# A fused attention and mixture-of-experts layer on one core: order of the setup and of POOL's row writes

## The chip, the cores and the metric

The kernel runs on one core of a Trainium2 chip. The time is device time in microseconds (us), the median of several executions. Engines are called PE (TensorE matmul; PEld is its weight load), DVE (VectorE), ACT (ScalarE), POOL (GpSimd) and SP (SyncE, which here only issues DMAs). A name followed by q is that engine's sequencer.

## What is computed

x is 32 sequences of 256 tokens of 128 numbers. Attention has 8 query heads in 2 groups, with keys and values of rank 32. Then two layer norms, a mixing product, a router that picks 2 of 8 experts for each token, and a last norm:

```python
x = layernorm(x + attention(x, wq, wk_down, wv_down, wk_up, wv_up, wo))
n = layer_norm(x, g1, be1)
x = x + n + (n @ mix_w + mix_b)
n = layer_norm(x, g2, be2)
probs = softmax(n @ router_w); topw, topi = top_k(probs, 2)
h = silu(einsum('td,edf->tef', n, w1) + b1)
y = einsum('tef,efd->ted', h, w2) + b2
x = layernorm(x + einsum('te,ted->td', combine(topw, topi), y))
```

## The kernel before

**Setup.** SP loads the weights. PE transposes wq and the up-projections, and folds them: the keys' up-projection into wq (tile absq, L673, scaled by DVE at L1207), the values' into wo (wvo, L679), the norms' gains and biases into the mixing and router weights (L684 to L686 on PE, L1193 to L1213 on DVE). A row of semaphores (w_in, const_ready, set_pe, set_act, set_dve) orders this; all of it is done before the attention part starts on PE.

**Attention part.** One step works on one sequence ("batch" b) with 32 steps, pipelined: in step b the engines do scores of b and b + 1, values of b, the output projection of b - 2, the first norm of b - 3 and the second of b - 4. `in_fours` writes the steps -2 to 11 out, loops over 12 to 27 in groups of four, and writes 28 to 31 out again. The router works on pairs of batches; DVE's 27 small operations of a pair (`ROUTE`) are spread over the steps. Each engine has its own program, in a fixed order; semaphores join them.

**POOL's step** (L554): centring (L565, tile cen), the sum x12 (L569), the first roots (L536 to L540, tile rs), x1 (L576), x1c (L579), the second roots of the batch before (L545 to L552: r, mr, nb), and row writes (L530): indirect DMAs that put the normed rows of a pair into the experts' queues in HBM, eight per pair (2 choices x 4 tiles). The rows come from rows_all in steps written out, and in the loop from stage, a copy (L519) that `fetch` makes; in steps written out `fetch` only counts a semaphore up. A pair's rows are written in an even step (2 before the second roots and 3 behind) and the odd one after it (2 and 1), four pairs behind.

**Tail.** After step 31 the remaining norms, routing and row writes follow in an order written out by hand (L604 to L619 on POOL; DVE L1498 to L1538). When all rows are written, SP loads blocks of 256 rows (L442) and the experts' part starts: 71 blocks, PE bound. The last part sums and norms.

The lines that the steps below touch: L372 to L383 and L419 to L423 (SP's loads and pad writes), L659 to L688 (PE's setup), L758 (x to columns), L768 and L778 (keys and queries), L702 to L712 (scores), L1020 to L1026 (ACT's setup), L1191 to L1214 (DVE's setup), L1221 (maxima), L1256 (logits, wants r), L590 and L596 (the tail's roots).

Of the kernel before, what the change touches and what calls it, by code (L numbers as in the profile page):

```python
# [10 lines left out]
ALU = mybir.AluOpType  # L11
# [3 lines left out]
P = 128  # L15
# [3 lines left out]
HEADS = 8  # L19
GROUPS = 2  # L20
# [61 lines left out]
def build(nc, x, wq, wk_down, wv_down, wk_up, wv_up, wo, g1, be1, mix_w, mix_b, g2, be2, router_w, w1, b1, w2, b2, out):  # L82
# [21 lines left out]
    with ExitStack() as ctx:  # L104
# [202 lines left out]
        SET_DVE = 17  # L307
# [63 lines left out]
        def _(sp):  # L371
# [5 lines left out]
            sp.dma_start(wo_sb[:], wo.rearrange("(h k) d -> k h d", h=HEADS)).then_inc(w_in[1], 16)  # L377
            sp.dma_start(vec_sb[0:32, :], b1.rearrange("e (f p) -> (e f) p", p=P)).then_inc(w_in[2], 16)
            for n, v in enumerate((g1, be1, g2, be2)):
                sp.dma_start(vec_sb[32 + n:33 + n, :], v.rearrange("(a d) -> a d", a=1)).then_inc(w_in[2], 16)  # L380
            sp.dma_start(mix_sb[:], mix_w).then_inc(w_in[2], 16)
            sp.dma_start(mixb_bc[:], mix_b.partition_broadcast(P)).then_inc(w_in[2], 16)
            sp.dma_start(rw_sb[:], router_w).then_inc(w_in[2], 16)  # L383

            def step(i):
                c, p = i.shift(3), i.shift(3).parity
                if c.exists():
                    wait(sp, xt_done, c.n(1, -1))
                    sp.dma_start(xq[:, p], x_t[dyn(c)]).then_inc(xq_in[p], 16)
                c = i.shift(-1)  # L390
# [18 lines left out]
                if isinstance(i.group, int) and 2 <= i.off < 2 + EXPERTS:  # L409
                    e = i.off - 2  # L410
                    sp.dma_start(w1_sb[:, e], w1[e]).then_inc(w_in[3], 16)
                    sp.dma_start(w2_sb[:, e], w2[e].rearrange("(f p) d -> p f d", p=P)).then_inc(w_in[4], 16)
                    sp.dma_start(b2_bc[:, e], b2[e].partition_broadcast(P)).then_inc(w_in[4], 16)

            def dyn(c):
                return c.n(1)


            sp.wait_ge(const_ready, CONSTS)  # L419
            for n in range(EXPERTS):  # L420
                sp.dma_start(queue_d[SPARE + n * BLOCK:SPARE + (n + 1) * BLOCK, :].rearrange("(m p) d -> p m d", p=P),
                             pad_rows[:]).then_inc(pads_sent, 16)
# [43 lines left out]
        def _(pool):  # L466
# [187 lines left out]
        def _(pe):  # L654
# [5 lines left out]
            pe.wait_ge(const_ready, CONSTS)  # L660
# [7 lines left out]
            pe.wait_ge(w_in[2], 16 * 8)  # L668
            tr(bank[3][:, 0:36], vec_sb[:], ident[0:36, 0:36]).then_inc(set_pe, 1)

            pe.wait_ge(set_act, 2)
            for h in range(HEADS):
                ins = mm(bank[4][:, h * LAT:(h + 1) * LAT], wqT[:, h, :], upT[:, 0, :], start=True, stop=True)  # L673
            ins.then_inc(set_pe, 1)

            pe.wait_ge(w_in[1], 16)
            for h in range(HEADS):
                g, r = divmod(h, REP)
                ins = mm(bank[5][LAT * r:LAT * (r + 1), g * P:(g + 1) * P], upT[:, 1, :], wo_sb[:, h, :],  # L679
                         start=True, stop=True)  # L680
            ins.then_inc(set_pe, 1)

            pe.wait_ge(set_dve, 12)
            mm(bank[6][:, P + EXPERTS:P + 2 * EXPERTS], average[:], rg[:], start=True, stop=True)  # L684
            mm(bank[6][:, 0:P], bcol[:, 0, :], mix_sb[:], start=True, stop=True)
            mm(bank[6][:, P:P + EXPERTS], bcol[:, 1, :], rw_sb[:], start=True, stop=True).then_inc(set_pe, 1)  # L686
            pe.wait_ge(set_act, 3)
            pe.wait_ge(set_dve, SET_DVE)  # L688

# [327 lines left out]
        def _(act):  # L1017
# [6 lines left out]
            act.wait_ge(set_pe, 5)  # L1024
            cp(wvo[:].rearrange("p g k -> p (g k)"), bank[5][:, 0:2 * P]).then_inc(set_act, 1)
            act.wait_ge(set_dve, SET_DVE)  # L1026

# [34 lines left out]
            def step(b):  # L1062
# [26 lines left out]
                if d.exists():  # L1089
# [4 lines left out]
                    ins.then_inc(z2_done, 1)  # L1094

# [85 lines left out]
        def _(dve):  # L1181
# [15 lines left out]

# [5 lines left out]
            link(v.tensor_scalar(bcol[:, 1, :], bcol[:, 1, :], vecT[:, 35:36], None, ALU.mult))  # L1203

            link(v.tensor_copy(wk_rep[:], wkv_sb[:, 0].unsqueeze(2).broadcast_to([P, GROUPS, REP, LAT])))
            dve.wait_ge(set_pe, 4)
            link(v.tensor_scalar(absq[:].rearrange("p h l -> p (h l)"), bank[4][:, 0:HEADS * LAT], SCALE, None, ALU.mult))  # L1207
            dve.wait_ge(set_pe, 6)
            v.tensor_tensor(c1[:], bank[6][:, 0:P], mixb_bc[:], ALU.add)
            link(v.tensor_copy(rb[:], bank[6][:, P:P + EXPERTS]))  # L1210
            link(v.tensor_tensor(rgc[:], rg[:], bank[6][:, P + EXPERTS:P + 2 * EXPERTS], ALU.subtract))
            link(v.memset(keep[:, :, 0:1], 0.0))
            link(v.tensor_copy(base, region[:]))  # L1213
            assert links[0] == SET_DVE, links[0]  # L1214
# [158 lines left out]
            def step(b):  # L1373
# [19 lines left out]
                else:  # L1393
                    route(b.shift(1).pair_shift(-3), 0, 2)

# [276 lines left out]
```

## Time and profile before

| what | us |
|---|---|
| median of 3 runs (817.17 to 818.77) | 817.37 |
| profiled execution, its own time | 820.94 |
| its span | 818.9 |
| PE, DVE, ACT, POOL busy | 693.3, 618.4, 520.1, 480.6 |
| attention part with its tail ends (last row write) | about 503 |

The span is what the profiler sees between the first and the last instruction; the rest of the execution's time lies around it. Busy shares are averages over parts with different limits.

### The profile page before, as it was taken

What the parts mean: (1) busy time and instruction counts of PE and PEld (TensorE: products, weight loads), DVE (VectorE), ACT (ScalarE), POOL (GpSimd) and SP (SyncE); (2) the same over time, 40 slices, a digit from 0 to 9 for tenths busy, and PEclk for the clock granted to TensorE, in tenths of its full rate; (3) what the DMA queues carried; (4) which work ended last, traced back from release to release, by engine and by line L of the source; (5) the groups of instructions that cost most, each with busy time, mean ns of one, the idle gap of its engine ahead of it and who ended that gap; (6) DMA issues with size and microseconds to landing.
All of it is one profiled execution on the core that took longest, in us unless ns stands there. A gap on an engine that the chain in (4) does not pass through costs nothing.

```text
span 818.9 us, 28673 instructions
## 1 busy us (share of the span) xinstructions
PE 693.3 (85%) x8227; PEld 615.5 (75%) x8228; DVE 618.4 (76%) x2179; ACT 520.1 (64%) x1289; POOL 480.6 (59%) x695
## 2 busy tenths in 40 slices
PE   5789999999999999999998742999999999998000
PEld 4577888888888788787886631999999999998000
DVE  2446788999998999999988865677777777776585
ACT  1457777777777777777775131766666666664155
POOL 2001535777777777777777664355555555556475
PEclk9889999999999999999999555999999999999555
DMA  5012324322122222212122113222222222221585
GB/s 136 14 35 59 113 63 116 110 77 76 48 73 62 62 59 64 72 51 73 50 62 66 55 40 106 68 76 78 70 77 77 72 73 72 68 81 44 175 265 176
DMA packets 78074, 65.84 MB, mean 80 GB/s; under 512 B 20019, under 2 KB 64542, under 8 KB 78008
## 3 DMA queue, kind: packets, MB, share of 16 engines
q1 hardware_dynamic: 69368, 47.95, 21.4%
q0 software_dynamic: 8640, 17.06, 6.4%
q8 instruction: 34, 0.56, 0.3%
q14 instruction: 32, 0.26, 0.1%
HBM read 41.04 MB, written 24.84 MB: 80 GB/s over the span
## 4 chain that ended last, share of the span: by engine, by line
PE 44%; POOL 28%; issue 18%; DVE 4%; POOLq 2%; ACT 2%; DMA 1%; SPq 0%; DVEq 0%; ACTq 0%
PE bank L998 15%; POOL queue_scratch L530 7%; PE scores L987 4%; PE scores L986 4%; PE scores L988 4%; POOL rs L540 3%; PE bank L727 3%; POOL r L548 2%; POOL r L644 2%; POOL x L569 2%; POOL x L576 2%; PE bank L974 2%; POOL x1c L579 2%; PE scores L702 2%; PE bank L742 1%
## 5 line engine op out<-in xcount | busy, mean ns | idle before, releaser
L628 POOL DMA_INDIRECT y_scratch<-yb,dest x142 | 138.0, 972 | 118.9 <-DVE gate_b L1600 93.9
L1155 ACT ACTIVATE hT<-scores,b_cur 128x256 f32<-128x256 f32 x284 | 111.2, 474 | 74.6 <-PE scores L988 73.6
L1034 ACT ACTIVATE probsT<-bank 128x512 f32<-128x512 f32 x192 | 113.3, 608 | 49.3 <-PE bank L727 49.3
L998 PE MATMUL bank<-w_sb,hT 128*128 x1136 | 138.3, 275 | 0.0
L998 PEld LDWEIGHTS bank<-w_sb,hT 128*128 128x128 f32 x1136 | 132.3, 192 | 0.0
L727 PE MATMUL bank<-ident,diff 128*128 128x128 f32 x768 | 118.3, 284 | 1.0 <-ACT ys L1060 1.0
L1221 DVE TENSOR_REDUCE negm<-scores 128x4 f32<-128x1024 f32 x64 | 78.2, 1222 | 34.9 <-PE scores L712 34.8
L727 PEld LDWEIGHTS bank<-ident,diff 128*128 128x128 f32 x768 | 84.7, 142 | 20.3 <-issue 12.5
L1044 ACT ACTIVATE diff<-scores,negm 128x256 f32<-128x256 f32 (+1 forms) x256 | 86.9, 432 | 6.5 <-DVE negm L1222 6.4
L986 PE MATMUL scores<-zT_hi,w_cur 128*128 128x256 f32 x284 | 86.3, 304 | 0.0
L987 PE MATMUL scores<-zT_lo,w_cur 128*128 128x256 f32 x284 | 80.5, 283 | 0.0
L988 PE MATMUL scores<-zT_hi,w_cur 128*128 128x256 f32 x284 | 80.1, 282 | 0.0
L530 POOL DMA_INDIRECT queue_scratch<-rows_all,slots x64 | 65.5, 1023 | 21.3 <-issue 20.0
L530 POOL DMA_INDIRECT queue_scratch<-stage,slots x64 | 65.7, 1026 | 20.6 <-issue 20.6
L565 POOL TENSOR_TENSOR cen<-a_sb,mv 128x256 f32<-128x256 f32 x29 | 18.0, 621 | 101.2 <-DVE mv L1267 95.5
L1606 DVE CAST w_cur<-w_sb 128x512 fp32r x71 | 32.2, 453 | 50.6 <-issue 30.2
L742 PE MATMUL bank<-probsT,v_sb 128*32 128x256 f32 (+1 forms) x1024 | 66.6, 332 | 1.5 <-DVE logits L1256 1.2
L746 PE MATMUL bank<-probsT,ones_col 128*32 128x256 f32 (+1 forms) x1024 | 65.0, 326 | 0.0
L702 PE MATMUL scores<-k_sb,q_sb 32*128 32x256 f32 x512 | 46.4, 430 | 14.3 <-ACT diff L1044 12.3
L1060 ACT COPY ys<-bank 128x512 f32<-128x512 f32 x64 | 38.6, 603 | 29.1 <-PE bank L746 28.2
L987 PEld LDWEIGHTS scores<-zT_lo,w_cur 128*128 128x128 f32 x284 | 54.7, 192 | 0.0
L986 PEld LDWEIGHTS scores<-zT_hi,w_cur 128*128 128x128 f32 x284 | 54.4, 192 | 0.2 <-ACT w_cur L1164 0.2
(226 smaller groups left out, 1700.5 us busy)
## 6 DMA issues: line engine op xcount, KB each, us to landing
xb<-queue_scratch SPq DMA_DIRECT2D x71, 132.0 KB, 2.1
rec_bc<-recips_scratch SPq DMA_DIRECT2D x128, 64.0 KB
yv<-y_scratch SPq DMA_DIRECT2D x32, 256.0 KB, 3.1
xq<-in_L_attn_x SPq DMA_DIRECT2D x32, 128.0 KB, 2.4
xr<-in_L_attn_x SPq DMA_DIRECT2D x32, 128.0 KB, 2.4
w_sb<-in_L_ffn_w SPq DMA_DIRECT2D x16, 256.0 KB, 3.2
out<-o_sb SPq DMA_DIRECT2D x16, 256.0 KB, 2.5
y_scratch<-yb,dest POOLq DMA_INDIRECT x142
```

The lines of the kernel that those rows point to most:

```text
L530: pool.indirect_dma_start(out=queue_d, out_offset=bass.IndirectOffsetOnAxis(ap=slots[:, q.parity, k, t:t + 1], axis=0), in_=row, in_offset ...
L628: pool.indirect_dma_start(out=y_d, out_offset=bass.IndirectOffsetOnAxis(ap=dest[:, p, m:m + 1], axis=0), in_=yb[:, p, m, :], in_offset=Non ...
L727: ins = tr(o[:, r * P:(r + 1) * P], diff[:, g, r, at:at + P], ident[:])
L742: mm(o[LAT * r:LAT * (r + 1), at:T], v_sb[:, p, n, g, :], pt, start=first, stop=not first, skip_group_check=True)
L986: mm(o, hi, zT_hi[:, p], start=True, stop=False)
L987: mm(o, hi, zT_lo[:, p], start=False, stop=False)
L988: ins = mm(o, lo, zT_hi[:, p], start=False, stop=True)
L998: ins = mm(bank[4 + p][:, m * P:(m + 1) * P], hT[:, p, f, m * P:(m + 1) * P], w2_sb[:, bass.ds(e, 1), f, :].rearrange("p e d -> p (e d)"), ...
L1034: nc.scalar.activation(probsT[:, g, f].rearrange("p r k -> p (r k)"), ring(f"f{f}", g, c)[:], ACT.Exp).then_inc(exp_done, 1)
L1044: ins = nc.scalar.activation(diff[:, g, r, at:at + n], X[:, r, at:at + n], ACT.Identity, bias=negm[:, g, t, r:r + 1])
L1155: nc.scalar.activation(hT[:, p, f, :], bank[2 * p + f // 2][:, (f % 2) * BLOCK:(f % 2 + 1) * BLOCK], ACT.Silu, bias=b1_cur[:, p, f:f + 1]) ...
L1221: v.tensor_reduce(negm[:, g, 1], X[:, :, 0:T], axis=AX.X, op=ALU.max, negate=True)
```

## The change

SP loads x of the first batch behind the five attention weights, and the other nine loads behind it; the eight pad writes move from the beginning into the steps 2 to 9. PE starts with half of the constants, folds only the queries and makes the first scores; the other folds follow them, in banks of the ring. DVE and ACT follow in the same order. On POOL a pair's first three row writes move into the odd step before, with the fetch ahead of them, and the even step has the other five. `fetch` now makes its copy in steps written out as well. The tail's list starts three writes later.

```diff
@@ SP
-            sp.dma_start(wo_sb[:], wo...).then_inc(w_in[1], 16)
...
+            def rest_of_weights():
+                sp.dma_start(wo_sb[:], wo...).then_inc(w_in[1], 16)
+                sp.dma_start(vec_sb[0:32, :], b1...).then_inc(w_in[2], 16)
...
                     sp.dma_start(xq[:, p], x_t[dyn(c)]).then_inc(xq_in[p], 16)
+                if isinstance(i.group, int) and i.off == -3:
+                    rest_of_weights()
...
                 if isinstance(i.group, int) and 2 <= i.off < 2 + EXPERTS:
                     e = i.off - 2
+                    sp.wait_ge(const_ready, CONSTS)
+                    sp.dma_start(queue_d[SPARE + e * BLOCK:SPARE + (e + 1) * BLOCK, :]..., pad_rows[:]).then_inc(pads_sent, 16)
...
-            sp.wait_ge(const_ready, CONSTS)
-            for n in range(EXPERTS):
-                sp.dma_start(queue_d[SPARE + n * BLOCK:SPARE + (n + 1) * BLOCK, :]..., pad_rows[:]).then_inc(pads_sent, 16)
@@ POOL: fetch
                 wait(pool, z2_done, q.n(2, 2))
-                if isinstance(q.group, int):
-                    pool.sem_inc(r_pool)
-                    return
-
                 pool.tensor_copy(stage[:, q.parity], rows_all[:, bass.ds(q.n(RT), RT), :]).then_inc(r_pool, 1)
@@ POOL: step
                 q = b.pair_shift(-4)
-                if even:
-                    fetch(q)
...
-                enqueue(q, range(0, 2) if even else range(5, 7))
+                if even:
+                    enqueue(q, range(3, 6))
                 if old.exists():
                     second_roots(old)
-                enqueue(q, range(2, 5) if even else range(7, 8))
+                if even:
+                    enqueue(q, range(6, 8))
+                else:
+                    q = b.pair_shift(-3)
+                    fetch(q)
+                    enqueue(q, range(0, 3))
@@ POOL: tail
             second_root(0)
             first_root(1)
-            send(before, range(0, 3))
+            send(before, range(3, 5))
             second_root(1)
-            send(before, range(3, 8))
-            send(q0, range(0, 2))
+            send(before, range(5, 8))
+            send(q0, range(0, 3))
             first_root(2)
-            send(q0, range(2, 4))
+            send(q0, range(3, 6))
             second_root(2)
-            send(q0, range(4, 5))
+            send(q0, range(6, 7))
             first_root(3)
-            send(q0, range(5, 8))
+            send(q0, range(7, 8))
+            send(q1, range(0, 2))
             second_root(3)
-            send(q1, range(0, 8))
+            send(q1, range(2, 8))
             send(q2, range(0, 8))
@@ PE
             pe.wait_ge(w_in[0], 80)
-            pe.wait_ge(const_ready, CONSTS)
+            pe.wait_ge(const_ready, 16)
...
+            def setup_queries():
+
+                pe.wait_ge(set_act, 2)
+                for h in range(HEADS):
+                    ins = mm(bank[0][:, h * LAT:(h + 1) * LAT], wqT[:, h, :], upT[:, 0, :], start=True, stop=True)
+                ins.then_inc(set_pe, 1)
+                pe.wait_ge(w_in[2], 16 * 8)
+                tr(bank[3][:, 0:36], vec_sb[:], ident[0:36, 0:36]).then_inc(set_pe, 1)
+                pe.wait_ge(const_ready, CONSTS)
+                pe.wait_ge(set_dve, VEC)
+
+            def setup_rest():
+
+                o = ring("m1", 1, Item(0, -1, NB))
+                pe.wait_ge(w_in[1], 16)
+                pe.wait_ge(k_read, 1)
...
+                ins.then_inc(set_pe, 1)
+                o = ring("wvo", 1, Item(0, -1, NB))
+                pe.wait_ge(q_read, 1)
+                pe.wait_ge(set_dve, SCALED)
+                mm(o[:, P + EXPERTS:P + 2 * EXPERTS], average[:], rg[:], start=True, stop=True)
...
             def step(b):
+                at = b.off if isinstance(b.group, int) else None
+                if at == -1:
+                    setup_queries()
                 scores(b, 1)
                 fill(b, 0, 0)
+                if at == 0:
+                    pe.wait_ge(set_act, 3)
+                    pe.wait_ge(set_dve, SET_DVE)
                 keys(b.shift(1), b)
...
                 x_to_columns(b.shift(2), b)
+                if at == -1:
+                    setup_rest()
@@ ACT: step, at its end
+                if isinstance(b.group, int) and b.off == -1:
+                    wait(act, set_pe, 5)
+                    cp(wvo[:].rearrange("p g k -> p (g k)"), ring("m1", 1, b)[:, 0:2 * P]).then_inc(set_act, 1)
@@ DVE
-            dve.wait_ge(const_ready, CONSTS)
-            dve.wait_ge(set_pe, 3)
-            link(v.tensor_copy(vecT[:], bank[3][:, 0:36]))
+            dve.wait_ge(const_ready, 2)
...
+            dve.wait_ge(w_in[0], 80)
+            link(v.tensor_copy(wk_rep[:], ...))
+            dve.wait_ge(set_pe, 3)
+            link(v.tensor_scalar(absq[:].rearrange("p h l -> p (h l)"), bank[0][:, 0:HEADS * LAT], SCALE, None, ALU.mult))
+            dve.wait_ge(set_pe, 4)
+            link(v.tensor_copy(vecT[:], bank[3][:, 0:36]))
+            assert links[0] == VEC, links[0]
...
+            def setup_rest():
+
+                o = ring("wvo", 1, Item(0, -1, NB))
+                dve.wait_ge(set_pe, 6)
+                v.tensor_tensor(c1[:], o[:, 0:P], mixb_bc[:], ALU.add)
...
+                if isinstance(b.group, int) and b.off == -1:
+                    setup_rest()
```

## Rows read from the trace of the kernel before

**Rows 1.** The page, part 4: engines' shares of the chain that ended last.
```profile
PE 44%; POOL 28%; issue 18%; DVE 4%; POOLq 2%; ACT 2%; DMA 1%; SPq 0%; DVEq 0%; ACTq 0%
```

**Rows 2.** Timeline, first 23 us: start, duration, engine, line, tile, count, [idle before <- releaser].
```profile
9.83 3.62 PE L673 MATMUL bank<-upT,wqT 128*128 128x32 f32 x16 [0.35 <-ACT wqT L1023]
...
10.96 14.00 SPq L389 DMA_DIRECT2D xq<-in_L_attn_x  x4
...
13.91 0.42 DVE L1207 TENSOR_SCALAR absq<-bank 128x256 f32<-128x256 f32 x1
...
16.69 0.18 DVE L1213 COPY counts<-region 128x8 f32<-128x8 f32 x1
...
18.15 2.07 PE L768 MATMUL bank<-xT,wk_rep 128*128 128x256 f32 x4 [0.52 <-ACT xT L1054]
...
22.69 0.71 PE L702 MATMUL scores<-k_sb,q_sb 32*128 32x256 f32 x8 [0.77 <-ACT q_sb L1054]
```

**Rows 3.** Timeline of PE and DVE, the last setup product and the next gaps.
```profile
15.41 0.43 PE L686 MATMUL bank<-rw_sb,bcol 128*128 128x8 f32 x2
...
27.32 1.24 PE L702 MATMUL scores<-k_sb,q_sb 32*128 32x256 f32 x8 [2.76 <-ACT diff L1044]
...
29.30 1.23 DVE L1221 TENSOR_REDUCE negm<-scores 128x4 f32<-128x1024 f32 x1 [2.45 <-PE scores L712]
```

**Rows 4.** Windows of PE: stretch, its length, PE busy, granted clock, DMA share, GB/s.
```profile
30.00:32.00 2.00, 2.00 (x7) 0.50 0.00 0
```

**Rows 5.** Timeline of POOL and DVE, steps 12 and 13 of the loop.
```profile
186.80 0.61 POOL L565 TENSOR_TENSOR cen<-a_sb,mv 128x256 f32<-128x256 f32 x1 [0.70 <-POOL stage L519]
...
195.11 0.72 POOL L548 TENSOR_TENSOR r<-ve,half_neg 128x2 f32<-128x2 f32 x1 [0.34 <-POOL ve L545]
...
198.03 0.35 DVE L1256 SCALAR_TENSOR_TENSOR logits<-bank,r,rb 128x8 f32<-128x8 f32 x2
...
200.79 0.63 POOL L565 TENSOR_TENSOR cen<-a_sb,mv 128x256 f32<-128x256 f32 x1
...
210.15 0.24 POOL L552 TENSOR_SCALAR nb<-mr 128x2 f32<-128x2 f32 x1 [0.20 <-POOL mr L550]
210.89 1.07 POOL L530 DMA_INDIRECT queue_scratch<-stage,slots  x1 [0.50 <-issue]
211.97 0.64 POOL L519 COPY stage<-rows_all 128x528 f32 x1
...
211.98 0.68 DVE L1320 TENSOR_TENSOR shifted<-logits,top_max 128x32 f32<-128x32 f32 x1
...
213.21 0.61 POOL L565 TENSOR_TENSOR cen<-a_sb,mv 128x256 f32<-128x256 f32 x1 [0.60 <-POOL stage L519]
```

**Rows 6.** Timeline of POOL, the centrings that begin steps 8, 28 and 30.
```profile
134.72 0.61 POOL L565 TENSOR_TENSOR cen<-a_sb,mv 128x256 f32<-128x256 f32 x1 [5.47 <-DVE mv L1267]
...
397.00 0.61 POOL L565 TENSOR_TENSOR cen<-a_sb,mv 128x256 f32<-128x256 f32 x1 [0.17 <-issue]
...
422.69 0.61 POOL L565 TENSOR_TENSOR cen<-a_sb,mv 128x256 f32<-128x256 f32 x1 [0.44 <-DVE mv L1267]
```

**Rows 7.** Timeline of POOL and DVE in the tail.
```profile
448.78 0.74 POOL L596 TENSOR_TENSOR r<-ve,half_neg 128x2 f32<-128x2 f32 x1 [0.68 <-DVE ve L1429]
...
475.37 1.17 POOL L530 DMA_INDIRECT queue_scratch<-rows_all,slots  x1 [0.20 <-issue]
...
477.32 0.17 DVE L1351 COPY rows_all<-top_w 128x8 f32<-128x8 f32 x1
...
480.01 0.72 POOL L596 TENSOR_TENSOR r<-ve,half_neg 128x2 f32<-128x2 f32 x1 [0.90 <-DVE ve L1429]
...
484.20 0.97 POOL L530 DMA_INDIRECT queue_scratch<-rows_all,slots  x1 [2.22 <-issue]
...
502.50 0.97 POOL L530 DMA_INDIRECT queue_scratch<-rows_all,slots  x1 [0.30 <-issue]
```

More of the change, by code:

```diff
@@ L306, in build @@
         PLAN = 15
-        SET_DVE = 17
+        VEC, SCALED, SET_DVE = 7, 13, 17
         CONSTS = 28
@@ L376, in _ @@
             sp.dma_start(wkv_sb[:, 1], wv_down.rearrange("d (g l) -> d g l", g=GROUPS)).then_inc(w_in[0], 16)
[L377 to L383, printed above, removed]
+            def rest_of_weights():
+                sp.dma_start(wo_sb[:], wo.rearrange("(h k) d -> k h d", h=HEADS)).then_inc(w_in[1], 16)
+                sp.dma_start(vec_sb[0:32, :], b1.rearrange("e (f p) -> (e f) p", p=P)).then_inc(w_in[2], 16)
+                for n, v in enumerate((g1, be1, g2, be2)):
+                    sp.dma_start(vec_sb[32 + n:33 + n, :], v.rearrange("(a d) -> a d", a=1)).then_inc(w_in[2], 16)
+                sp.dma_start(mix_sb[:], mix_w).then_inc(w_in[2], 16)
+                sp.dma_start(mixb_bc[:], mix_b.partition_broadcast(P)).then_inc(w_in[2], 16)
+                sp.dma_start(rw_sb[:], router_w).then_inc(w_in[2], 16)
             def step(i):
@@ L410, in step @@
                     e = i.off - 2
+                    sp.wait_ge(const_ready, CONSTS)
+                    sp.dma_start(queue_d[SPARE + e * BLOCK:SPARE + (e + 1) * BLOCK, :].rearrange("(m p) d -> p m d", p=P),
+                                 pad_rows[:]).then_inc(pads_sent, 16)
                     sp.dma_start(w1_sb[:, e], w1[e]).then_inc(w_in[3], 16)
@@ L416, in dyn @@
                 return c.n(1)
-            sp.wait_ge(const_ready, CONSTS)
-            for n in range(EXPERTS):
-                sp.dma_start(queue_d[SPARE + n * BLOCK:SPARE + (n + 1) * BLOCK, :].rearrange("(m p) d -> p m d", p=P),
-                             pad_rows[:]).then_inc(pads_sent, 16)
             in_fours(sp, NB, step, before=3, after=1, first=3)
@@ L666, in _ @@
             ins.then_inc(set_pe, 1)
[L668 to L688, printed above, removed]
+            def setup_queries():
[7 more added lines that the diff above has]
+                pe.wait_ge(set_dve, VEC)
@@ new lines, in setup_rest @@
+            def setup_rest():
+                o = ring("m1", 1, Item(0, -1, NB))
+                pe.wait_ge(w_in[1], 16)
+                pe.wait_ge(k_read, 1)
+                for h in range(HEADS):
+                    g, r = divmod(h, REP)
+                    ins = mm(o[LAT * r:LAT * (r + 1), g * P:(g + 1) * P], upT[:, 1, :], wo_sb[:, h, :],
+                             start=True, stop=True)
+                ins.then_inc(set_pe, 1)
[3 more added lines that the diff above has]
+                mm(o[:, P + EXPERTS:P + 2 * EXPERTS], average[:], rg[:], start=True, stop=True)
+                mm(o[:, 0:P], bcol[:, 0, :], mix_sb[:], start=True, stop=True)
+                mm(o[:, P:P + EXPERTS], bcol[:, 1, :], rw_sb[:], start=True, stop=True).then_inc(set_pe, 1)
@@ L1023, in _ @@
             cp(wqT[:, 4:8].rearrange("p h k -> p (h k)"), bank[2][:]).then_inc(set_act, 1)
-            act.wait_ge(set_pe, 5)
-            cp(wvo[:].rearrange("p g k -> p (g k)"), bank[5][:, 0:2 * P]).then_inc(set_act, 1)
-            act.wait_ge(set_dve, SET_DVE)
             def exps(c, g, f):
@@ L1196, in _ @@
                 link(v.tensor_scalar(mask_bf[rows], ahead[rows], float(-LAT * r), MASKED, ALU.is_lt, ALU.mult))
+            dve.wait_ge(w_in[0], 80)
+            link(v.tensor_copy(wk_rep[:], wkv_sb[:, 0].unsqueeze(2).broadcast_to([P, GROUPS, REP, LAT])))
+            dve.wait_ge(set_pe, 3)
[3 more added lines that the diff above has]
+            assert links[0] == VEC, links[0]
+            dve.wait_ge(const_ready, CONSTS)
             link(v.tensor_tensor(mix_sb[:], mix_sb[:], ident[:], ALU.add))
@@ L1203, in _ @@
             link(v.tensor_scalar(bcol[:, 1, :], bcol[:, 1, :], vecT[:, 35:36], None, ALU.mult))
[L1205 to L1214, printed above, removed]
+            assert links[0] == SCALED, links[0]
+            def setup_rest():
+                o = ring("wvo", 1, Item(0, -1, NB))
+                dve.wait_ge(set_pe, 6)
+                v.tensor_tensor(c1[:], o[:, 0:P], mixb_bc[:], ALU.add)
+                link(v.tensor_copy(rb[:], o[:, P:P + EXPERTS]))
+                link(v.tensor_tensor(rgc[:], rg[:], o[:, P + EXPERTS:P + 2 * EXPERTS], ALU.subtract))
+                link(v.memset(keep[:, :, 0:1], 0.0))
+                link(v.tensor_copy(base, region[:]))
+                assert links[0] == SET_DVE, links[0]
             def maxes(c, g):
```

## The prediction

> **What bounds the kernel now.** I read the page first. Its chain of work that ended last [rows 1] goes through PE (44%), POOL (28%) and "issue" (18%). The chain in order of time splits the attention part at 140 us: before it PE, ACT and DVE alternate, and then nearly every piece is POOL's, or its sequencer's, until the last row write at 502.50 [rows 7]. The timeline of the first 30 us shows what the first scores wait for: PE ends the query product at 9.83 + 3.62 = 13.45, but the first keys start at 18.15 and the first scores at 22.69 [rows 2]. Between lie the output product, the folded biases, DVE's last constants (until 16.69 + 0.18 = 16.87) and the transpose of x. The x loads themselves are issued only from 10.96, behind fourteen other loads and eight pad writes [rows 2].
>
> In the loop POOL is without a gap: step 12 (even) runs from its centring at 186.80 to the next at 200.79, 13.99 us, step 13 (odd) from there to 213.21, 12.42 us, together 26.4, and no idle time is put down to another engine [rows 5]. So a microsecond added to POOL there is a microsecond of the kernel, and one removed from DVE is none, as long as POOL sets the pace.
>
> **Beginning.** The queries' product still starts at 9.83, behind ACT's copies of wq [rows 2]. The transpose of x moves into PE's wait for those copies, so its price falls away (xq is now the sixth load, issued near 3 us, since 22 requests took until 10.96, at most 0.5 each). From 13.45 the new order wants DVE's scaling of the queries, 0.42 for 256 columns [rows 2], and its copy of the vectors, 36 columns; for that copy and the hand-overs I put 0.3. So the keys start at 13.45 + 0.42 + 0.3 = 14.15 and not at 18.15: 4.0 us. PE no longer waits for POOL's last twelve constants, an estimate of 0.2 more, since the loads land at about the same time. I take -4.2. The bounds: -3.0, should the vectors' loads or the hand-overs come a microsecond later, and -6, should the keys' products also run faster (rival one).
>
> What is moved behind the first scores has cover. On PE the output product to the last bias product takes from 13.45 to 15.41 + 0.43 = 15.84, 2.4 us [rows 2, 3]; PE there idles 2.76 us for ACT's subtraction before the scores at 27.32 [rows 3]. DVE's five last constants take 16.87 - 15.84 = 1.03 us [rows 2, 3] behind its subtraction, where it idles 2.45 us before the maxima at 29.30 [rows 3]; ACT's copy of wvo is shorter still. PE checks both only behind its first transposes of step 0. Each costs 0 here; without cover 2.4 us of PE would come back, less what the idle time takes. On SP nine loads move behind xq of batch 0 and ahead of xq of batch 1, which is wanted only after the first scores: 0. The eight pad writes, one behind the xr load in each of the steps 2 to 9, hold the later requests of SP by at most 0.5 us each; they are queued ahead of the next batch's requests, which come microseconds later: 0, with 0.5 at most where the sums' round trip is late.
>
> **POOL's steps.** An even step had two writes, the second roots, three writes, and a fetch ahead; now three, the roots, two. An odd step had two, roots, one; now roots, fetch, three. So 5 + 3 writes and one fetch in a pair of steps stay, and no write changes price. What changes is what stands between. Before, the copy to stage started 0.01 after the write at 210.89 + 1.07 and the centring 1.25 after it [rows 5]; now the copy follows the roots and the first write follows the copy. A write behind the roots starts 0.50 after nb [rows 5], and the same is due behind the copy. In exchange the gap ahead of the centring goes, which three writes ahead of it cover, and so does the gap ahead of the write after x1c. I take 0 for a pair, bounds -0.2 and +0.6. DVE gets r2 2.6 us earlier in odd steps and 1.3 later in even ones. There the root ended at 195.11 + 0.72 = 195.83 and DVE used it at 198.03 [rows 5], 2.2 later, so a wait doesn't arise.
>
> The diff also drops the early return for steps written out, so the copy is made in the steps 7, 9, 27, 29 and 31 too, besides those that served the loop before (8 copies before, 13 after). A copy costs POOL 1.25 - 0.17 = 1.08 us: with it the centring starts 1.25 after the last write, without it 0.17 [rows 5, 6]. Step 7: POOL idles 5.47 us behind it, until 134.72 [rows 6]; fetch and three writes take 1.08 + 0.50 + 3 x 1.28 = 5.4: cover just enough, I take +0.1. Steps 9 and 27 have no slack: 1.08 each. Step 29 is followed by 0.44 us of waiting for DVE [rows 6]: 0.64. Step 31: POOL reaches the first root of the tail 1.08 later, of which 0.68 was waiting [rows 7]: 0.4. Sum +3.3; bounds 0 (if POOL doesn't set the pace in those steps) and +5.4 (five at full price).
>
> **Tail.** Three writes of pair 12 leave it, since they are made in step 31. Until the root at 480.01 PE and DVE set the time, and POOL waits for them. Behind this root stood sixteen writes to the one at 502.50; fourteen stand there now: -2 x 1.28 = -2.56. But two writes of pair 14 now stand ahead of that root, and the first must wait for DVE's last entry of the pair, 477.32 + 0.17 = 477.49, where a write at 475.37 ends at 476.54 [rows 7]: 477.5 + 0.5 + 1.0 + 0.3 + 1.0 = 480.3, and the root comes at about 480.4, +0.4. The pause of 2.22 us ahead of the write at 484.20 has no releaser in the trace [rows 7]; I leave it in. Tail: -2.1; bounds -4.3 (the pause gone as well) and 0.
>
> **Sum.** -4.2 + 0 + 3.3 - 2.1 = -3.0 us. The profiled execution took 820.94 (span 818.9), so its like would take 817.9; it stood 3.6 over the median of the runs, 817.37. From the median: **814.4 us**. From no change a measurement here tells about 0.2%, 1.6 us.
>
> **Rivals.**
> One, the clock. PE's granted clock was 0.50 (1.2 GHz) from 30 to 32 us, in which PE was busy throughout, after 2.76 us of idling that ended at 27.32 [rows 3, 4]. The setup products now fill that idling. If the clock stays at 2.4 GHz, the some 5.6 us of PE work from 27.32 to about 33 on the chain shrink by half at most, some 2 us; with the keys' and queries' products at full clock too, 4 us: 812.4 to 810.4. Against it: the products that fill the gap are small ones, and such products from 9.83 to 15.84 did not spare the keys at 18.15 their 2.07 us for four [rows 2]. The Trainium skill, "TensorE: Matmul & The Clock Gate", Part 1 (the HAM clock gate), has the throttled state as the default, which activity releases; by that rule this rival would come true. Chance 0.2.
>
> Two, POOL isn't the pacemaker. DVE runs nearly without gaps in the loop as well. Then the added copies cost nothing: 811.1. For it: DVE's L1320 starts at 211.98 beside the copy and ends at 212.66, 0.05 after it [rows 5], and that meeting goes away when the copy moves. Against it: POOL waits for nobody there. The Trainium skill, "SBUF — State Buffer", section "SBUF: two separate sides", says that DVE with two SBUF inputs and GpSimd take a shared pair of ports as an exclusive lock; by that rule the trace agrees, and what DVE gains is the rest of that hold. Chance 0.1.
>
> Three, slower. The copy now stands in series: roots, wait, copy, wait for its semaphore, preparation, write. In the loop 0.60 us already lie between the copy's end and the centring [rows 5]. If that and the 0.50 of preparation add up and nothing goes in exchange, an odd step gains 0.6. Eleven odd steps (9 to 29) pay it: +6.6, so 821.0. From 0.27 us per pair the gain is gone, from 0.42 the kernel is measurably slower. Chance 0.13.
>
> Four, hardly a change: the copies at full price in all five steps (+5.4) and the tail's writes held by the pause and the longer wait (-1): 817.6. Chance 0.12.
>
> **Numbers.** Forecast 0.45, rivals 0.2, 0.1, 0.13, 0.12. The forecast's own spread is 812.5 to 816.5, so about a seventh of it lies within 0.2% of no change. Faster by over 0.2%: 0.38 + 0.2 + 0.1 = 0.68; within: 0.07 + 0.11 = 0.18, slower: 0.13 + 0.01 = 0.14. Range 810.0 to 818.0: it takes in the clock with both of its parts, the second rival and the fourth; the third stays out.
>
> **What would show it.** First scores near 18.5 us, PE without a long gap before the next ones; the granted clock around 24 tells rival one. POOL: 12.4 and 14.0 us from centring to centring in odd and even steps of the loop; odd steps of 13 or more are rival three; step 27 a microsecond longer than it was. In the tail fourteen writes behind the last root, and the last write near 499 to 500. The forecast is wrong if the first scores come later than 19.7, if the pair in the loop isn't within 0.2 of 26.4, or if the first copies (step 7) push the centring of step 8.

## The result: 4.5 us less, with terms that cancel

The changed kernel took 813.93 us (median of 20 runs, 811.07 to 817.93), the kernel before 818.42 (20 runs). The ratio is 0.9945, 95% interval 0.993 to 0.996: faster, by 4.5 us where the forecast had 3.0 (0.996). That 813.93 stands so near the forecast's 814.4 us is in part luck: the forecast started from the median of three runs, 817.37, and twenty give 818.42. A second set of runs beside the experiments gave 0.9944 (0.9926 to 0.9962). The profiled execution took 815.32 us with a span of 813.3, against 820.94 and 818.9 before.

The changed kernel's page, part 4, the engines' shares of the chain that ended last:

```profile
PE 49%; issue 15%; DVE 14%; POOL 13%; DMA 3%; ACT 2%; SPq 1%; DVEq 1%; POOLq 1%; ACTq 0%
```

POOL's share fell from 28% [rows 1] to 13%. That is less than it seems: the steps of the loop are as long as they were, and what changed is mostly through whom the chain is followed back. The timeline of PE, first 31 us (start, duration, engine, line, tiles, count, idle before and its releaser):

```profile
5.41 0.42 PE L665 MATMUL scores<-ident,up_sb 32*128 32x32 f32 x2 [5.41 <-DMA wkv_sb<-in_L_attn_wv_down]
...
8.89 3.62 PE L675 MATMUL scores<-upT,wqT 128*128 128x32 f32 x16 [0.73 <-ACT wqT L1040]
...
13.38 2.05 PE L777 MATMUL bank<-xT,wk_rep 128*128 128x256 f32 x4 [0.62 <-issue]
...
17.90 0.71 PE L711 MATMUL scores<-k_sb,q_sb 32*128 32x256 f32 x8 [0.77 <-ACT q_sb L1067]
...
22.53 0.71 PE L711 MATMUL scores<-k_sb,q_sb 32*128 32x256 f32 x8 [1.42 <-ACT diff L1057]
...
30.09 0.71 PE L711 MATMUL scores<-k_sb,q_sb 32*128 32x256 f32 x8 [1.64 <-ACT diff L1057]
```

The keys start at 13.38 instead of 18.15 [rows 2]. The second scores come at 22.53 and take 0.71 us; before they came at 27.32 and took 1.24 [rows 3]. The clock did fall, but behind the start of the second scores and no longer ahead of it. Windows of PE (stretch, length, busy time of each engine, granted clock, DMA share, GB/s), the kernel before:

```profile
24.00:26.00 2.00, 0.56 (x5) 0.32 (x4) 1.97 (x3) 0.44 (x2) 0.00 (x0) 0.80 0.13 36
26.00:28.00 2.00, 0.68 (x8) 0.66 (x12) 0.85 (x2) 1.44 (x5) 0.00 (x0) 0.50 0.32 96
```

And the changed kernel:

```profile
22.00:24.00 2.00, 1.47 (x36) 1.45 (x37) 0.94 (x7) 0.92 (x4) 0.00 (x0) 0.97 0.06 17
24.00:26.00 2.00, 2.00 (x7) 1.62 (x6) 1.97 (x3) 0.60 (x1) 0.00 (x0) 0.50 0.03 8
```

Steps 9 to 11 hold what the forecast had not: DVE waits for the softmax sums that SP fetches, and PE for DVE and ACT. Timeline of SP, DVE and PE there:

```profile
146.16 0.53 SPq L396 DMA_DIRECT2D sums_scratch<-ys  x1
149.53 0.33 SPq L398 DMA_DIRECT2D sums<-sums_scratch  x1
...
151.17 0.25 DVE L1262 RECIPROCAL recips<-sums 128x16 f32<-128x16 f32 x1 [1.29 <-DMA sums<-sums_scratch]
...
165.26 0.71 PE L711 MATMUL scores<-k_sb,q_sb 32*128 32x256 f32 x8 [0.66 <-ACT diff L1057]
...
165.63 0.25 DVE L1262 RECIPROCAL recips<-sums 128x16 f32<-128x16 f32 x1 [0.83 <-DMA sums<-sums_scratch]
...
167.14 0.63 PE L736 MATMUL bank<-ident,diff 128*128 128x128 f32 x4 [0.83 <-issue]
```

SP may read the sums back only when their write has landed, 149.53 - 146.16 = 3.37 us after its issue. The reciprocals are queued ahead of the work that PE needs. In this trace step 11 took PE 14.41 us from keys to keys, where each step from 7 to 12 took 12.84 before.

POOL, the centrings that begin steps 8 and 28, and what stands ahead of the second:

```profile
127.68 0.63 POOL L561 TENSOR_TENSOR cen<-a_sb,mv 128x256 f32<-128x256 f32 x1
...
386.32 0.62 POOL L517 COPY stage<-rows_all 128x528 f32 x1
387.84 1.10 POOL L528 DMA_INDIRECT queue_scratch<-stage,slots  x1 [0.90 <-POOL stage L517]
...
391.50 0.63 POOL L561 TENSOR_TENSOR cen<-a_sb,mv 128x256 f32<-128x256 f32 x1
```

Step 8's centring no longer waits: the idle time of 5.47 us [rows 6] is just used up. Step 27 took 391.50 - 379.11 = 12.39 us, where it had taken 397.00 - 385.65 = 11.35. The tail:

```profile
443.80 0.75 POOL L598 TENSOR_TENSOR r<-ve,half_neg 128x2 f32<-128x2 f32 x1
...
473.30 0.97 POOL L528 DMA_INDIRECT queue_scratch<-rows_all,slots  x1 [1.92 <-DVE rows_all L1373]
476.56 0.98 POOL L528 DMA_INDIRECT queue_scratch<-rows_all,slots  x1 [2.30 <-issue]
477.55 0.75 POOL L598 TENSOR_TENSOR r<-ve,half_neg 128x2 f32<-128x2 f32 x1
...
495.97 1.02 POOL L528 DMA_INDIRECT queue_scratch<-rows_all,slots  x1 [0.30 <-issue]
```

The pause without a releaser, which stood behind the last root [rows 7], now stands ahead of it and makes it late. Where the 5.6 us of span went, from the two timelines:

| stretch | before | after | difference | forecast |
|---|---|---|---|---|
| to the first keys | 18.15 | 13.38 | -4.77 | -4.2 |
| first keys to POOL's first centring | 51.87 | 49.74 | -2.13 | 0 (rival one) |
| to the centring of step 8 | 64.70 | 64.56 | -0.14 | +0.1 |
| step 8 to step 16 | 105.10 | 106.23 | +1.13 | +1.08 |
| step 16 to step 27 | 145.83 | 145.20 | -0.63 | 0 |
| step 27 | 11.35 | 12.39 | +1.04 | +1.08 |
| steps 28 to 30 | 39.58 | 40.11 | +0.53 | +0.64 |
| last centring to last write | 65.92 | 64.36 | -1.56 | -1.7 |
| behind the last write | 316.40 | 317.33 | +0.93 | 0 |

The +1.13 looks like the forecast's copy of step 9, and the experiments show that it is mostly something else. The last row is scatter: it lies between 316.2 and 317.5 in all fourteen traces.

### The profile page after: what moved, and what is told of

Its sections match the earlier page's. It is cut to its first block, busy times and chain, and to the rows that moved or that the text cites. A ratio compares the mean times of both kernels' runs of the same rounds, so it can differ in the third digit from the quotient of the medians.

```text
span 813.3 us, 28678 instructions
## 1 busy us (share of the span) xinstructions
PE 691.5 (85%) x8227; PEld 613.6 (75%) x8228; DVE 615.6 (76%) x2179; ACT 521.2 (64%) x1289; POOL 483.7 (59%) x700
## 4 chain that ended last, share of the span: by engine, by line
PE 49%; issue 15%; DVE 14%; POOL 13%; DMA 3%; ACT 2%; SPq 1%; DVEq 1%; POOLq 1%; ACTq 0%
PE bank L1015 16%; PE scores L1003 4%; PE scores L1004 4%; PE bank L736 4%; PE scores L1005 4%; POOL queue_scratch L528 4%; PE bank L751 2%; DVE negm L1244 2%; POOL r L647 2%; PE bank L991 2%; PE scores L711 2%; PE bank L755 2%; PE bank L777 2%; PE bank L787 2%; ACT diff L1057 1%
```

## The experiments

Three questions were open: what each half of the change is worth, whether the clock's -2.1 belongs to the change, and what the losses in the steps 9 to 11 and in the tail come from. All runs together (us; "keys" is the start of the first keys, "K to C" the time from there to POOL's first centring, "8 to 16" that between the centrings of these steps). Each ratio is to runs of the kernel before made beside it, and these were not the same for all rows: their median was 818.66 for after_again to no_copies, 819.54 for warm to pads_early, 818.48 for the last four. So ratios can be compared down the table, medians only within a set:

| kernel | median | ratio to before, interval | profiled | keys | K to C | 8 to 16 |
|---|---|---|---|---|---|---|
| before | 818.42 | | 820.94 | 18.15 | 51.87 | 105.10 |
| changed | 813.93 | 0.9945 (0.993-0.996) | 815.32 | 13.38 | 49.74 | 106.23 |
| after_again | 814.32 | 0.9944 (0.9926-0.9962) | 815.83 | 13.42 | 47.97 | 108.54 |
| setup_only | 815.67 | 0.9971 (0.9947-0.9996) | 815.62 | 13.39 | 48.67 | 107.93 |
| pool_only | 818.46 | 0.9995 (0.9976-1.0014) | 822.34 | 18.14 | 53.47 | 104.83 |
| no_copies | 816.82 | 0.9964 (0.9944-0.9985) | 817.53 | 13.42 | 52.90 | 106.84 |
| warm | 814.47 | 0.9929 (0.9904-0.9954) | 815.75 | 13.44 | 47.07 | 108.18 |
| tail_back | 816.34 | 0.9964 (0.9939-0.9989) | 815.19 | 13.41 | 47.82 | 105.96 |
| consts_28 | 816.68 | 0.9961 (0.9933-0.9989) | 821.89 | 15.36 | 52.88 | 106.90 |
| pads_early | 813.97 | 0.9920 (0.9892-0.9948) | 810.44 | 13.52 | 46.41 | 105.23 |
| setup_pads | 813.24 | 0.9940 (0.9926-0.9954) | 812.49 | 13.43 | 48.06 | 105.25 |
| pads_no_copies | 813.18 | 0.9942 (0.9926-0.9959) | 810.33 | 13.50 | 46.40 | 105.56 |
| shift_8 | 813.86 | 0.9943 (0.9926-0.9960) | 814.62 | 13.59 | 48.62 | 105.97 |
| shift_24 | 813.51 | 0.9944 (0.9926-0.9962) | 815.56 | 13.52 | 51.78 | 105.11 |

**The beginning alone.** The changed kernel with the functions fetch, step and the tail of POOL as before.

> The beginning of the changed kernel with the POOL engine of the kernel before (fetch, row writes and tail as they were). Theory A (the two halves add up; the beginning brought 4.8 us at the first scores and 2.2 more by step 8, because PE's clock rises for good three steps sooner): x12 of step 8 starts near 128.3 as in the changed kernel, the loop and the tail have the lengths of the kernel before, and the time is 7.0 us under the kernel before (6.0 to 8.0). Theory B (only the head counts, and the 2.2 us by step 8 came from POOL's or the writes' new order): -4.8, x12 of step 8 near 130.5. Theory C (PE's gain is given back because POOL sets the pace of the loop): under -4.

Its trace (PE, then DVE and PE in step 10):

```profile
17.91 1.24 PE L710 MATMUL scores<-k_sb,q_sb 32*128 32x256 f32 x8 [0.77 <-ACT q_sb L1066]
...
26.29 1.03 PE L776 MATMUL bank<-xT,wk_rep 128*128 128x256 f32 x4
...
151.87 0.25 DVE L1261 RECIPROCAL recips<-sums 128x16 f32<-128x16 f32 x1 [1.45 <-DMA sums<-sums_scratch]
...
153.38 0.63 PE L735 MATMUL bank<-ident,diff 128*128 128x128 f32 x4 [1.30 <-issue]
```

The median is only 3.0 under the kernel before. Step 8's centring came at 126.79, even sooner than theory A wanted, but 2.8 us were lost from there to step 16 (107.93 against 105.10), with POOL's program the same as before. So theory A was wrong in "the loop has its old length", and theory C, whose size fits, in the reason: nobody waits for POOL there. DVE waits 1.45 us for the sums, and PE loses 1.30 next.

**POOL's part alone.**

> The kernel before, with the stage copies, the row writes and the tail of the changed kernel. Theory A (the copies cost about 1 us in each of steps 9 and 27 and 0.5 in steps 29 and 31, the tail gives 1.35 back): slower than the kernel before by 0.7 us (0 to +2.0), ratio 1.001. Theory B (the copies are free, POOL is not what the first steps wait for; the tail alone counts): -1.4 us. Theory C (the reordering costs in every odd step): +4 or more.

Ratio 0.9995, no change that can be told: between A and B. The trace has both of A's terms: step 27 takes 12.40 (11.35 before), and the last write follows the last centring by 64.37 instead of 65.92. The copy in step 7 costs nothing up to the centring of step 8 (64.71 against 64.70), that in step 9 0.4 up to the centring of step 12 (52.48 against 52.08), and by step 16 that is made up (104.83 against 105.10). The clock's part can be read from its first scores, which took 0.71 and 1.24 us in the kernel before:

```profile
22.69 1.23 PE L703 MATMUL scores<-k_sb,q_sb 32*128 32x256 f32 x8 [0.77 <-ACT q_sb L1055]
...
28.09 1.24 PE L703 MATMUL scores<-k_sb,q_sb 32*128 32x256 f32 x8 [2.06 <-ACT diff L1045]
```

Nothing that differs between the two kernels has run by then, and "K to C" is 53.47 instead of 51.87.

**The changed kernel once more.**

> The changed kernel itself, to stand on the same chip beside the three others. Theory A: -4.0 to -5.0 us against the kernel before, and equal to the sum of what the beginning alone and POOL's part alone give, within 1 us. Theory B (the halves are not independent): off from that sum by more than 1 us.

-4.3 us; the halves sum to -3.0 - 0.2 = -3.2, 1.1 less, which the intervals don't tell apart: theory A in the first number, theory B by 0.1 us in the second. Its trace differs from the first one of the same kernel by 1.8 us in "K to C" and by 2.3 in "8 to 16". The latter is in part a clock that fell once more: the granted clock is 1.00 up to 166 us, 0.75 from 166 to 168 and 0.50 from 168 to 170, behind idle times of 1.24 and 0.94 us on PE, and PE's step from 167.18 on takes 14.44 us instead of 13.01. The rest are longer waits in the steps before.

**Without the copies written out.**

```diff
+                if isinstance(q.group, int) and q.off != 2:
+                    pool.sem_inc(r_pool)
+                    return
                 pool.tensor_copy(stage[:, q.parity], rows_all[:, bass.ds(q.n(RT), RT), :]).then_inc(r_pool, 1)
```

> The changed kernel without the stage copies of the pairs that are called with a constant number, in steps 7, 9, 29 and 31 (the rows of the first pair and of the last are not staged anew, so the queues of those pairs take whatever the buffer holds, and part of the output is left wrong). Theory A (each copy lies on POOL's path): 1.5 us (1 to 2.5) under the changed kernel, of it 0.5 between x12 of step 28 and x12 of step 31. Theory B (DVE's and PE's waits take the copies' place): under 0.3 us.

The expectation was wrong on what is left out: these pairs' writes read the rows where they lie, and only the pair of the third slot, whose second half is written in the loop, needs the stage. Step 29 shrank from 12.28 to 11.50, so its copy costs 0.8 there, as theory A has it, and step 30 was no longer for it (13.87 after 14.00). The time (0.9964) is not under the changed kernel's. The trace says why it can't decide: its "K to C" is 52.90, 3 us over the changed kernel's, with the same work.

**The pads at once and early.** In steps 2 to 9 SP sends 132 KB of pads each, between the xr load and 512 KB of weights. Here all eight go in step 0:

```diff
+                if isinstance(i.group, int) and i.off == 0:
+                    sp.wait_ge(const_ready, CONSTS)
+                    for n in range(EXPERTS):
+                        sp.dma_start(queue_d[SPARE + n * BLOCK:SPARE + (n + 1) * BLOCK, :].rearrange("(m p) d -> p m d", p=P),
+                                     pad_rows[:]).then_inc(pads_sent, 16)
                 if isinstance(i.group, int) and 2 <= i.off < 2 + EXPERTS:
-                    sp.wait_ge(const_ready, CONSTS)
-                    sp.dma_start(queue_d[SPARE + e * BLOCK:SPARE + (e + 1) * BLOCK, :].rearrange("(m p) d -> p m d", p=P),
-                                 pad_rows[:]).then_inc(pads_sent, 16)
```

> The changed kernel with the eight pad transfers of 132 KB sent together in step 0 of SP, ahead of the experts' weights, instead of one each in steps 2 to 9. The trace of the changed kernel has a loss between the first centring of step 8 and that of step 12 (53.2 us, and 54.7 with the beginning alone, where the kernel before has 52.1), in which DVE's reciprocals wait up to 1.5 us for the sums that SP fetches. Theory A (the pads stand in the queues ahead of the sums' round trip): those waits are gone, the stretch takes 52.1 to 52.5, and the kernel is 1 to 2 us under the changed one. Theory B (the weights alone delay the sums, because the kernel is now ahead of them): the stretch stays at 53 or more, and the time is that of the changed kernel.

Timeline of SP and DVE in its step 9:

```profile
142.91 0.53 SPq L396 DMA_DIRECT2D sums_scratch<-ys  x1
145.58 0.32 SPq L398 DMA_DIRECT2D sums<-sums_scratch  x1
...
147.45 0.24 DVE L1264 RECIPROCAL recips<-sums 128x16 f32<-128x16 f32 x1
```

The write of the sums lands 2.67 us after its issue instead of 3.37, and in the next step in 1.99 (156.83 - 154.84) instead of 3.49 (162.49 - 159.00). The reciprocals wait for nothing, and PE's steps 7 to 12 are 12.84 us each, as before the change. Theory A, a little short of its numbers: 52.75 from step 8 to step 12. Over all traces the column "8 to 16" goes with the pads: 105.1 to 106.0 in the five with early pads (mean 105.4), 106.0 to 108.5 in the seven with late ones (mean 107.2), 105.1 and 104.8 with the old beginning. So the late pads cost 1.8 us on average, and 1.6 without after_again, whose clock fell there. The waits go the same way: between 100 and 200 us DVE's reciprocals wait for the sums two to five times in each of the seven, for 0.18 to 1.64 us, and in the five once, for 0.21. How long the write takes doesn't decide it alone: in the kernel before one took 3.39 us (152.26 to 155.65) without a pad ahead of it, and PE's step stayed at 12.84. The Trainium skill, "DMA: Bandwidth & Descriptors", section "Queues, rings and completion order", says that each DMA engine consumes the descriptors of a ring in their order; the shorter landings of the 8 KB of sums without the pads agree with that. In time, the beginning alone seems to gain by it: 0.9971 (0.9947 to 0.9996) becomes 0.9940 (0.9926 to 0.9954, setup_pads), intervals that still touch. For the whole change the four kernels with early pads have 0.9920 to 0.9944 against its 0.9945 and 0.9944, which settles nothing.

**The beginning with early pads, POOL as before.**

> The beginning of the changed kernel with the pads all in step 0, and POOL's steps and tail as in the kernel before: against the run with the pads in step 0 and POOL as changed it tells what POOL's part is worth. Theory A (POOL's part costs about 1.0 in step 27 and 0.5 to 0.9 in steps 29 and 31 and gives 1.35 back in the tail and a few tenths in the loop): within 0.7 us of that run, step 28's centring follows step 27's by 11.4 us instead of 12.4, and the last write stands 65.9 us behind the last centring instead of 64.4. Theory B (with the pads out of the way POOL's new order pays): 1.5 us or more above that run. The stretch from step 8's centring to step 16's takes 105.1 us (107.9 with the beginning alone and late pads).

The centring that begins step 28 in its trace:

```profile
388.13 0.61 POOL L569 TENSOR_TENSOR cen<-a_sb,mv 128x256 f32<-128x256 f32 x1 [0.22 <-issue]
```

Step 27 takes 388.13 - 376.74 = 11.39, "8 to 16" 105.25, and the tail 65.73: theory A in each number. POOL's part of the change is worth nothing that these times show, with early pads as by itself.

**Early pads, no copies.** The two edits above together.

> The changed kernel with the pads in step 0 and without the stage copies of steps 7, 9, 29 and 31 (the writes of those pairs read the rows where they are, as they do in every kernel here, so nothing of the computation is left out; the expectation of the earlier run without copies was wrong in that). Theory A (the copy of step 29 costs what the run without copies showed, 0.85 of 12.35 us between the centrings of steps 29 and 30, and those of 7 and 9 count now that the sums are not late): 1 to 2 us under the run with the pads alone. Theory B (only step 29's counts): 0.8 under it.

Theory B at most: the last centring comes at 427.68 against 427.62 in pads_early. Step 29 is 0.5 shorter and the step after it 0.24 longer; 0.49 gained by step 12 is gone by step 16, with waits for the reciprocals' broadcast (0.99 us at 154.60) in between. Only in the tail something stays: the last write 63.92 behind the last centring instead of 64.38, the copy of step 31.

**Filling PE's waits.**

```diff
+            def warm(name, half, n):
+                o = ring(name, half, Item(0, -1, NB))
+                for k in range(n):
+                    at = 2 * P + k % 2 * P
+                    tr(o[:, at:at + P], ident[:], ident[:])
```

> The changed kernel with 21 transposes of the identity into bank space that nobody reads, where PE waits in steps -1 and 0 (3, 8 and 10 of them). Between the start of the first keys and the first centring of POOL the six traces so far take 48.0 to 53.5 us, with the same work. Theory A (that spread is PE's clock, lost in those waits): the stretch takes under 48.5 in every trace, and the median falls by 1 to 2 us and its spread narrows. Theory B (the clock falls for another reason than the waits): the stretch stays within 48 to 53, the time within 0.5 us of the changed kernel or above it.

"K to C" is 47.07, as theory A wants, but pads_early had 46.41 and 46.40 stands in pads_no_copies without any filling, and the times spread wider (812.01 to 827.79), not narrower. Something may be in it: the first scores took 1.24 us and the second ones 0.71, where the other five traces of the new beginning with first scores of 1.24 have 1.24 for the second too. One trace can't show that the filling did it, and the ratio, 0.9929 (0.9904 to 0.9954), can't be told from the 0.9944 without filling. Inconclusive; what raises the clock stays open.

**The tail's two writes put back.**

```diff
-            send(q1, range(0, 2))
             second_root(3)
-            send(q1, range(2, 8))
+            send(q1, range(0, 8))
```

> The changed kernel with the first two row writes of the last pair but one put back behind the last root, so that 16 writes follow it instead of 14. Theory A (the pause of 2.2 us stands where the program stands, so it falls ahead of the root in the changed kernel and delays it): the last root comes 2.5 to 3 us sooner against step 31's centring, 16 writes follow it with the pause among them, and the end is within 0.3 us of the changed kernel's. Theory B (the pause hangs on the root): it stays ahead of the root. By my forecast's sum the time would be 2.1 us longer.

```profile
473.12 0.72 POOL L598 TENSOR_TENSOR r<-ve,half_neg 128x2 f32<-128x2 f32 x1 [3.46 <-DVE ve L1452]
...
477.31 0.97 POOL L528 DMA_INDIRECT queue_scratch<-rows_all,slots  x1 [2.22 <-issue]
...
495.60 0.97 POOL L528 DMA_INDIRECT queue_scratch<-rows_all,slots  x1 [0.30 <-issue]
```

The root comes 2.7 us sooner (43.23 behind the last centring, 45.94 in the changed kernel), as theory A said, and the pause is behind it. The last write is later by 1.35 all the same (65.71 against 64.36): theory A had said 0.3 at most. Behind the root stand 4.06 us more (22.48 against 18.42: two writes and the pause), and the earlier root gives only 2.71 of them back.

**Is the pause tied to the program's place?** 8 and then 24 increments of an unused semaphore in POOL's tail, ahead of its second root, where it idles 2.2 us; the base is pads_early.

```diff
             send(before, range(3, 5))
+            for _ in range(8):
+                pool.sem_inc(S["apart_pool"])
             second_root(1)
```

> The kernel with the pads in step 0, and 8 increments of a semaphore that nobody waits for in POOL's tail, where POOL waits 2.2 us for the variances of the second root. Nothing else moves. Theory A (the pause of 2.0 to 2.3 us in front of the 16th write of the tail belongs to a position in POOL's program): it stands one or more writes earlier, and if that is where POOL waits for DVE, the last root comes up to 2 us sooner. Theory B (it belongs to that write and to what it waits for): it stays in front of the 16th write with its size.

> The same with 24 increments. Theory A: the pause stands further ahead still than with 8, by about twice to three times as far. The time is within 0.5 us of the run with the pads alone, or up to 2 us under it where the pause falls into POOL's wait of 3.1 us for the third root. Theory B: no move, the same time.

With 24:

```profile
474.65 1.22 POOL L530 DMA_INDIRECT queue_scratch<-rows_all,slots  x1 [1.92 <-DVE rows_all L1377]
477.92 0.97 POOL L530 DMA_INDIRECT queue_scratch<-rows_all,slots  x1 [2.05 <-issue]
478.91 0.74 POOL L600 TENSOR_TENSOR r<-ve,half_neg 128x2 f32<-128x2 f32 x1
```

Theory A falls: the pause stays ahead of the same write. Counted from the first row write it is the 114th of 128, the second of the pair of batches whose writes begin with the 113th, in all fourteen traces (2.04 to 2.30 us), whether the last root, other writes or 24 more instructions stand ahead of it. What it waits for stays open.

**PE's first wait for all constants.**

```diff
-            pe.wait_ge(const_ready, 16)
+            pe.wait_ge(const_ready, CONSTS)
```

> The changed kernel with PE's first wait for all 28 constants, as before. Theory A (POOL's constants were the last thing that PE waited for): PE starts at 6.4 instead of 5.4 us, and the first keys come 0.9 to 1.0 later, at 14.3. Theory B (the weights' transfers are the last): start and keys unchanged within 0.2 us. The time itself can't tell them apart.

Its timeline of DVE, POOL and PE:

```profile
1.64 2.17 DVE L1210 TENSOR_SCALAR mask_bf<-ahead 32x512 bf16<-32x512 f32 x4 [1.51 <-POOL ahead L473]
...
1.99 0.59 POOL L482 MEMSET pad_rows<- 128x264 f32 x1
...
3.02 0.41 POOL L485 MEMSET keep<- 128x40 f32 x1
...
7.42 0.39 PE L665 MATMUL scores<-ident,up_sb 32*128 32x32 f32 x2 [7.42 <-POOL chunk_bf L506]
```

Theory A in kind, and twice its size: PE starts 2.0 us later, and the keys too (15.36). In the kernel before POOL's constants let PE go at 6.38; there the same two rows of POOL took 0.31 and 0.13 us, and DVE's masks came at 9.82, behind them. Now DVE makes the masks from 1.64 on, beside POOL, and POOL's constants take longer; the changed kernel has the same 0.59 and 0.41, but its PE no longer waits for the last of them. The Trainium skill, "SBUF — State Buffer", section "SBUF: two separate sides", has DVE in a two-port mode and GpSimd exclude each other on a shared pair of ports; the rows agree in so far as POOL's fills are stretched while DVE's masks run and not in the kernel before, where DVE waits. That it was this lock wasn't tried separately.

## Why the forecast came out near, step by step

- **Beginning, -4.2: right in kind, 0.6 too small.** The keys gained 4.77. The estimate of 0.2 for the last twelve constants was the mis-sized part: PE started 0.97 sooner (5.41 against 6.38). The rest is 3.8, where 4.0 was computed (whose terms add up to 14.17, not 14.15).
- **Moved work on PE and DVE, 0: right, at the clock of these traces.** The second scores follow the first by 4.63 us in both kernels. Where the first scores took 1.24 us they follow by 5.67 in the new beginning (setup_only, no_copies and three more) and by 5.40 in the old one (pool_only), so there 0.3 shows.
- **Pads on SP, 0 "with 0.5 at most where the sums' round trip is late": this step failed.** The place was named and the price was too low: about 1.8 us on average between the centrings of steps 8 and 16. I had counted the requests on SP (0.5 each) and not the 132 KB ahead of an 8 KB transfer that DVE waits for.
- **The copies, +3.3: about +2.** Step 27 was right (+1.04 for +1.08), steps 28 to 30 nearly (+0.53 for +0.64), and step 31 too by pads_no_copies (0.46 for 0.4). Step 9 was mis-sized: by the kernels that differ only in POOL's part (pool_only against before, pads_early against setup_pads) it costs 0.4 us up to step 12 and nothing up to step 16 (-0.27 and -0.02), not 1.08, so POOL alone didn't set the pace there. In pads_no_copies leaving it out brought nothing by step 16 either. That the table has +1.13 for these steps, so near to +1.08, is chance: by the runs above the pads stand behind it.
- **A pair of the loop, 0: right within its bounds.** From step 16 to step 27 the change gains 0.63 us, some 0.1 a pair.
- **Tail with step 31, -1.7: the number was met (-1.56), by two errors that cancel, which is luck.** The last root came 2.51 later against the last centring and not 0.8 (0.4 for step 31's copy, 0.4 for the two writes), since the pause moved ahead of it; and behind the root 4.07 fell away and not 2.56, since the pause of 2.22 did (another of 0.65 came). I had left it in its place by the root.
- **Rival one, the clock: not settled.** The traced pair shows its -2.13, but "K to C" follows the clock in every trace: 46.4 us with first scores of 0.71 and no stretch granted 0.50 ahead of POOL's first centring (pads_early, pads_no_copies), 47.8 to 48.1 with one such stretch (three traces), 49.74 with two (the changed kernel). With first and second scores of 1.24 it is 48.6 to 48.7 without such a stretch, 51.78 with one, 52.9 with two. At this last pattern the old beginning took 53.47 (pool_only) and the new one 52.90 and 52.88 (no_copies, consts_28), so at an equal clock the change is worth about 0.6 us here. The rest lies in the pattern, which differs between runs of the same beginning. Whether the new order makes the good patterns likelier stays open: the old beginning's two traces have 51.87 and 53.47, the new one's ten with the same work on PE (without warm and consts_28) 46.4 to 52.9, mean 48.8. The kernel before's own trace was 2.5 over its median. Without this row the table sums to -3.5, and to -4.4 without the scatter of the last row too, near to the -4.5 of the medians; with the mean of 1.8 for the pads in place of this trace's +1.13 it is -3.7, and 0.8 is left for it. The Trainium skill, "TensorE: Matmul & The Clock Gate", Part 1, warns that the number of products at the low clock at a kernel's start differs from run to run; here the first scores took 0.71 us in some traces and 1.24 in others of the same beginning.
- **Rivals two and three fell.** The copies cost in step 27; odd steps in the loop stayed at 12.4. **Rival four** was right that POOL's half is worth about nothing (0.9995), and wrong in the whole, because the beginning is worth more than it costs.

So the forecast of the time held because the pads' loss (1.8 us) was set off by a larger head start (0.6), cheaper copies (1.3) and a slightly shorter loop (0.6). With the mean loss for the pads all steps sum to some -3.7 us; what is left to the measured -4.5 no step shows, and the clock's pattern in the first steps may hold it.

## What to carry to other kernels

When transfers move out of a prologue into steps, price the bytes that stand ahead of the smallest transfer somebody waits for, not the requests; send them where no round trip is pending. A head start that one engine gains is kept only as far as the other round trips have slack, so look at each wait that was just met before. And where the clock falls and rises in the first steps, one trace of each kernel can't price it: compare the same stretch over several.

## What the hardware showed unexpectedly

- Row writes on POOL: a pause of 2.0 to 2.3 us ahead of the 114th of 128, in fourteen traces of thirteen kernels with different instructions ahead of it; cause open.
- A fill of 128x264 by POOL took 0.59 us beside DVE's masks and 0.31 without them, one of 128x40 0.41 instead of 0.13: the longer times in all twelve traces of the new beginning, the shorter ones in both of the old one.
- The granted clock in the views reads 1.00 from the start on, also while scores take 1.24 us (17.91 in setup_only) instead of 0.71: at the start of this kernel durations tell the clock, and the views don't.
